# The output product leaves PSUM by ScalarE and is added to x by accumulating DMAs, in place of a VectorE addition

## What was changed

ScalarE copies each unit but (7, 3) from PSUM into one of two slots of a new SBUF buffer, `out_held` (`evict`). GpSimd then issues a DMA from that slot into x_ring that adds to what lies there (`add_out`), and `relu` waits for its landing. TensorE waits for the copy (`out_evicted`) before it writes the banks again. A copy into a slot waits until the DMA before it out of that slot has landed. The 31 VectorE additions are gone. The orders of ScalarE and GpSimd take in the new instructions, some ReLUs move in ScalarE's order, and the stores move with them. The orders of TensorE's and VectorE's other instructions stay.

```diff
+        out_held = sb("out_held", [P, 2, N // 2])
...
+        out_evicted = sems("out_evicted", 4)
...
+            def add_out(b, k, slot):
+                h, pair = k // 2, k % 2
+                after(out_evicted[k], b + 1)
+                after(res_added[k], 16 * b)
+                nc.gpsimd.dma_start(x_half(b, h)[:, half(pair)], out_held[:, slot, :], accum_op=ALU.add
+                                    ).then_inc(res_added[k], 16)
...
             save_theta_lo(3, 1)
+            add_out(0, 2, 0)
             save_phi_lo(3)
             save_level_1_lo(3)
+            add_out(0, 3, 1)
             save_theta_lo(3, 0)
+            add_out(0, 0, 0)
+            add_out(0, 1, 1)
...
+            add_out(5, 2, 1)
+            add_out(6, 2, 0)
+            add_out(6, 3, 1)
+            add_out(6, 1, 0)
+            add_out(6, 0, 1)
+            add_out(7, 2, 0)
+            add_out(7, 1, 1)
+            add_out(7, 0, 0)
...
             make_out(0, 3)
-            pe.wait_ge(res_added[2], 1)
+            pe.wait_ge(out_evicted[2], 1)
             make_out(0, 0)
...
-                    after(res_added[k], b + 1)
+                    after(res_added[k], 16 * (b + 1))
                     src = dst
...
+            def evict(b, k, slot):
+                after(out_made[k], b + 1)
+                nc.scalar.copy(pairs_of(out_held[:, slot, :]), unit(OUT_AT[b][k])).then_inc(out_evicted[k], 1)
...
-            relu(0, 3)
+            evict(0, 2, 0)
+            evict(0, 3, 1)
             relu(0, 2)
             exponentials(2, 3, 1)
             save_theta(3, 0)
+            relu(0, 3)
             save_theta_hi(3, 0)
             exponentials(2, 3, 0)
+            act.wait_ge(res_added[2], 16)
+            evict(0, 0, 0)
             coarse_exponentials(2, 0)
+            act.wait_ge(res_added[3], 16)
+            evict(0, 1, 1)
+            coarse_exponentials(2, 1)
+            relu(0, 0)
             relu(0, 1)
-            relu(0, 0)
-            coarse_exponentials(2, 1)
             coarse_exponentials(2, QUAD)
             exponentials(3, 0, 0)
...
+            act.wait_ge(res_added[0], 96)
+            evict(5, 1, 0)
             scale_gT(7, 3)
             scale_gT(7, 1)
             relu(5, 0)
             scale_gT(7, 2)
+            relu(5, 3)
             relu(5, 1)
             y_exponentials(6)
+            act.wait_ge(res_added[3], 96)
+            evict(5, 2, 1)
             scale_W(6)
-            relu(5, 3)
+            act.wait_ge(res_added[1], 96)
+            evict(6, 2, 0)
             relu(5, 2)
+            y_exponentials(7)
+            act.wait_ge(res_added[2], 96)
+            evict(6, 3, 1)
+            act.wait_ge(res_added[2], 112)
+            evict(6, 1, 0)
             relu(6, 2)
-            y_exponentials(7)
+            scale_W(7)
+            act.wait_ge(res_added[3], 112)
+            evict(6, 0, 1)
             relu(6, 3)
-            scale_W(7)
+            act.wait_ge(res_added[1], 112)
+            evict(7, 2, 0)
             relu(6, 1)
             relu(6, 0)
+            relu(7, 3)
+            act.wait_ge(res_added[0], 112)
+            evict(7, 1, 1)
+            act.wait_ge(res_added[2], 128)
+            evict(7, 0, 0)
             relu(7, 2)
-            relu(7, 3)
             relu(7, 1)
             relu(7, 0)
...
-            def residual(b, k):
-                h, pair = k // 2, k % 2
-                after(out_made[k], b + 1)
-                cols = pairs_of(x_half(b, h)[:, half(pair)])
-                nc.vector.tensor_tensor(cols, unit(OUT_AT[b][k]), cols, ALU.add).then_inc(res_added[k], 1)
...
-            residual(6, 0)
-            residual(7, 2)
-            residual(7, 1)
-            residual(7, 0)
```

More of the change, by code:

```diff
@@ L289, in _ @@
             load_x(3, 0)
+            store(0, 2)
             store(0, 3)
-            store(0, 2)
             load_x(4, 1)
+            store(0, 0)
             store(0, 1)
-            store(0, 0)
             load_x(4, 0)
@@ L304, in _ @@
             load_x(6, 0)
+            store(2, 2)
             store(2, 3)
-            store(2, 2)
             load_x(6, 1)
@@ L310, in _ @@
             load_x(7, 1)
+            store(3, 1)
             store(3, 0)
-            store(3, 1)
             load_x(7, 0)
             store(4, 0)
+            store(4, 3)
+            store(4, 2)
             store(4, 1)
-            store(4, 2)
-            store(4, 3)
             store(5, 0)
+            store(5, 3)
             store(5, 1)
-            store(5, 3)
             store(5, 2)
@@ L325, in _ @@
             store(6, 0)
+            store(7, 3)
             store(7, 2)
-            store(7, 3)
             store(7, 1)
@@ L427, in _ @@
             save_theta_lo(4, 1)
+            add_out(1, 3, 0)
             save_theta_lo(4, 0)
+            add_out(1, 2, 1)
             save_phi_lo(4)
+            add_out(1, 0, 0)
+            add_out(1, 1, 1)
             pair_half(5, 1)
@@ L435, in _ @@
             save_theta_lo(5, 1)
+            add_out(2, 0, 0)
             save_phi_lo(5)
+            add_out(2, 1, 1)
             save_theta_lo(5, 0)
+            add_out(2, 2, 0)
+            add_out(2, 3, 1)
             pair_half(6, 0)
@@ L443, in _ @@
             save_theta_lo(6, 1)
+            add_out(3, 3, 0)
+            add_out(3, 2, 1)
             save_theta_lo(6, 0)
+            add_out(3, 1, 0)
             level_1_phi(6)
+            add_out(3, 0, 1)
             pair_half(7, 1)
@@ L452, in _ @@
             level_1_phi(7)
+            add_out(4, 0, 0)
+            add_out(4, 3, 1)
+            add_out(4, 2, 0)
             save_theta_lo(7, 0)
             save_level_1_lo(7)
+            add_out(4, 1, 1)
+            add_out(5, 0, 0)
+            add_out(5, 3, 1)
+            add_out(5, 1, 0)
+            add_out(5, 2, 1)
[6 more added lines that the diff above has]
+            add_out(7, 0, 0)
         @block.tensor
@@ L638, in _ @@
             make_out(0, 3)
-            pe.wait_ge(res_added[2], 1)
+            pe.wait_ge(out_evicted[2], 1)
             make_out(0, 0)
-            pe.wait_ge(res_added[3], 1)
+            pe.wait_ge(out_evicted[3], 1)
             make_theta(3, 0)
@@ L651, in _ @@
             make_y(1, 0, 2)
-            pe.wait_ge(res_added[0], 1)
+            pe.wait_ge(out_evicted[0], 1)
             scores(3, 0, 0)
@@ L655, in _ @@
             make_y(1, 0, 0)
-            pe.wait_ge(res_added[1], 1)
+            pe.wait_ge(out_evicted[1], 1)
             scores(3, 0, 1)
@@ L690, in _ @@
             make_out(1, 0)
-            pe.wait_ge(res_added[3], 2)
+            pe.wait_ge(out_evicted[3], 2)
             make_out(1, 2)
@@ L697, in _ @@
             make_y(2, 3, 3)
-            pe.wait_ge(res_added[0], 2)
+            pe.wait_ge(out_evicted[0], 2)
             make_y(2, 2, 3)
             make_y(2, 2, 1)
-            pe.wait_ge(res_added[2], 2)
+            pe.wait_ge(out_evicted[2], 2)
             scores(4, 0, 0)
-            pe.wait_ge(res_added[1], 2)
+            pe.wait_ge(out_evicted[1], 2)
             scores(4, 0, 1)
@@ L740, in _ @@
             make_out(2, 1)
-            pe.wait_ge(res_added[0], 3)
+            pe.wait_ge(out_evicted[0], 3)
             make_theta(5, 0)
-            pe.wait_ge(res_added[1], 3)
+            pe.wait_ge(out_evicted[1], 3)
             make_out(2, 2)
@@ L751, in _ @@
             make_y(3, 0, 3)
-            pe.wait_ge(res_added[3], 3)
+            pe.wait_ge(out_evicted[3], 3)
             scores(5, 0, 1)
             make_y(3, 2, 3)
-            pe.wait_ge(res_added[2], 3)
+            pe.wait_ge(out_evicted[2], 3)
             scores(5, 0, 0)
@@ L796, in _ @@
             make_out(3, 0)
-            pe.wait_ge(res_added[3], 4)
+            pe.wait_ge(out_evicted[3], 4)
             make_out(3, 1)
-            pe.wait_ge(res_added[2], 4)
+            pe.wait_ge(out_evicted[2], 4)
             make_y(4, 3, 1)
@@ L804, in _ @@
             make_y(4, 3, 0)
-            pe.wait_ge(res_added[1], 4)
+            pe.wait_ge(out_evicted[1], 4)
             scores(6, 0, 0)
             make_y(4, 1, 1)
-            pe.wait_ge(res_added[0], 4)
+            pe.wait_ge(out_evicted[0], 4)
             make_y(4, 0, 3)
@@ L850, in _ @@
             make_y(5, 2, 1)
-            pe.wait_ge(res_added[0], 5)
+            pe.wait_ge(out_evicted[0], 5)
             scores(7, 0, 1)
@@ L854, in _ @@
             transpose_phi(7)
-            pe.wait_ge(res_added[2], 5)
+            pe.wait_ge(out_evicted[2], 5)
             make_y(5, 1, 0)
@@ L861, in _ @@
             make_y(5, 1, 2)
-            pe.wait_ge(res_added[3], 5)
+            pe.wait_ge(out_evicted[3], 5)
             make_y(5, 0, 2)
@@ L899, in _ @@
             make_y(6, 1, 2)
-            pe.wait_ge(res_added[1], 5)
+            pe.wait_ge(out_evicted[1], 5)
             make_out(5, 1)
-            pe.wait_ge(res_added[0], 6)
+            pe.wait_ge(out_evicted[0], 6)
             make_out(5, 2)
@@ L905, in _ @@
```

(84 more changed lines are left out.)

17 lines of the change are left out of this document (removed).

## The program it belongs to

```python
f = jnp.einsum('bnc,bcs->bns', theta, phi)
f = jax.nn.softmax(f, axis=-2)
y = jnp.einsum('bns,bsc->bnc', f, g_perm)
y = jax.nn.softmax(y, axis=-2)
y = jnp.swapaxes(y, 1, 2).reshape(B, C2, T, V)
y = conv1x1(y, W_w, W_b)
z = y + x
inv = jax.lax.rsqrt(bn_var + eps)
z = (z - bn_mean[None, :, None, None]) * (inv * bn_gamma)[None, :, None, None] + bn_beta[None, :, None, None]
return jax.nn.relu(z)
```

## Baseline

| | us |
|---|---|
| time, median of 3 runs | 300.38 (300.08 to 300.78) |
| span of the profiled execution, slowest core | 298.8 |
| spans of the 8 cores | 292.6 to 298.8 |
| TensorE busy | 276.8 (93%) |
| VectorE busy | 266.0 (89%) |
| ScalarE busy | 201.7 (68%) |
| GpSimd busy | 99.7 (33%) |

### One profiled run, no edit

The page is one execution under the profiler, slowest core; times in us unless marked ns, Lnnn a source line. Parts: engine busy times, 40 slices in busy tenths (PEclk is TensorE's granted clock), DMA queues, the critical chain, the costliest instruction groups (busy, mean ns, idle before and its releaser), DMA issues. The chain is left out here.

```text
span 298.8 us, 3395 instructions; the slowest of 8 cores (292.6 to 298.8 us)
## 1 busy us (share of the span) xinstructions
PE 276.8 (93%) x1016; PEld 185.2 (62%) x1016; DVE 266.0 (89%) x507; ACT 201.7 (68%) x330; POOL 99.7 (33%) x99
## 2 busy tenths in 40 slices
PE   7979797989989989999899979999999897999993
PEld 7757485747755667567555658666765575555551
DVE  0556859998999999999999998999999999999952
ACT  1338779569659647995498926896589438970674
POOL 1039991605033262332653171364524300000000
PEclk9999979999999999999999997999999999999998
DMA  5599000000005600055002730026300000151255
GB/s 151 163 281 319 18 2 0 2 1 0 0 2 202 234 4 1 0 192 217 32 0 82 251 110 0 1 112 219 111 0 0 2 0 0 55 213 66 110 219 219
DMA packets 10354, 26.83 MB, mean 90 GB/s; under 512 B 1504, under 2 KB 2144, under 8 KB 10336
## 3 DMA queue, kind: packets, MB, share of 16 engines
q1 hardware_dynamic: 9216, 26.22, 25.1%
q10 hardware_dynamic: 1120, 0.40, 0.6%
HBM read 13.51 MB, written 13.11 MB: 89 GB/s over the span
## 5 line engine op out<-in xcount | busy, mean ns | idle before, releaser
L520 PE MATMUL banks<-probs,gT_scaled 100*128 100x400 f32 (+1 forms) x256 | 91.5, 501 | 1.1 <-DVE probs L1387 1.0
L1015 ACT ACTIVATE probs<-banks,neg_max 125x800 f32<-125x800 f32 x64 | 58.8, 922 | 36.1 <-DVE neg_max L1312 34.0
L520 PEld LDWEIGHTS banks<-probs,gT_scaled 100*128 100x128 f32 (+1 forms) x256 | 47.8, 189 | 35.9 <-issue 4.0
L1387 DVE SCALAR_TENSOR_TENSOR probs<-pair_probs,ratio,probs 100x800 f32<-100x800 f32 x64 | 68.0, 1087 | 0.0
L512 PE MATMUL banks<-theta_hi,phi_hi 128*125 128x400 f32 x128 | 54.1, 422 | 8.7 <-DVE y_sb L1396 3.8
L535 PE MATMUL banks<-y_sb,Ww_scaled 128*128 128x400 f32 x128 | 46.3, 503 | 2.0 <-ACT theta L1002 1.0
L475 PE MATMUL banks<-x_ring,tw_sb 128*128 128x400 f32 x128 | 45.8, 502 | 1.6 <-ACT probs L1015 1.0
L513 PE MATMUL banks<-theta_lo,phi_hi 128*125 128x400 f32 x128 | 44.7, 349 | 0.0
L514 PE MATMUL banks<-theta_hi,phi_lo 128*125 128x400 f32 x128 | 44.7, 349 | 0.0
L382 POOL TENSOR_TENSOR theta_lo<-theta,theta_hi 128x800 fp32r<-128x800 f32 x14 | 28.9, 2066 | 47.2 <-ACT theta_hi L1007 47.1
L343 POOL TENSOR_TENSOR pair_sums<-x_ring 128x800 f32<-128x800 f32 x14 | 26.1, 1872 | 38.2 <-DMA x_ring<-in_x 38.2
(11 more groups left out here) (69 smaller groups left out, 301.7 us busy)
## 6 DMA issues: line engine op xcount, KB each, us to landing
x_ring<-in_x SPq DMA_DIRECT2D x32, 400.0 KB, 4.8
out<-x_ring SPq DMA_DIRECT2D x32, 400.0 KB, 2.5
tw_sb<-in_theta_wT ACTq DMA_DIRECT2D x1, 128.0 KB, 6.3
gw_sb<-in_g_wT ACTq DMA_DIRECT2D x1, 128.0 KB, 7.8
Ww_sb<-in_W_wT ACTq DMA_DIRECT2D x1, 128.0 KB, 8.2
tb_sb<-in_theta_b ACTq DMA_DIRECT2D x1, 0.5 KB, 8.8
gb_sb<-in_g_b ACTq DMA_DIRECT2D x1, 0.5 KB, 9.2
bn<-in_bn_params ACTq DMA_DIRECT2D x1, 5.0 KB, 7.8
```

What stands on the lines that cost most here:

```text
L520: nc.tensor.matmul(banks[:, Y_AT[b][c], 0:CW], gT_scaled[0:rows(t), b % 2, t * P:(t + 1) * P], probs[0:rows(t), b % 2, t, chunk(c)], start ...
L1015: nc.scalar.activation(pairs_of(probs[0:WL, b % 2, t, half(h)]), score_ps(b, t, h)[0:WL], ACT.Exp, bias=neg_max[0:WL, b % 2, t:t + 1], acc ...
L1387: nc.vector.scalar_tensor_tensor(out=probs[0:WK, b % 2, t, half(h)], in0=pair_probs[0:WK, b % 2, t // 2, half(h)], scalar=ratio[0:WK, b % ...
```

## On the chip

New time over old: 1.1663, so slower.

The changed kernel takes **351.29 us** (349.06 to 351.69), against 300.38 before: ratio 1.1663, 95% interval 1.1555 to 1.1771, so 51 us slower. The forecast was 308 (298 to 318). Some executions had cores at a lower granted clock throughout than the others and took longer: a median counts all executions, while ratios and comparisons of spans use only those executions and cores where that was not so.

The account below looks back on a forecast made before the run. VectorE and TensorE were taken to bound the kernel upstream, the chain of product, addition, ReLU and store its end. The sum 300.4 - 5 + 14 = 309 led to a forecast of 308 us, range 298 to 318.

Parts of the forecast that it names:

- VectorE and TensorE bound the kernel upstream: Before the end: both engines bound the kernel together, VectorE busy 39.8 of 40 us, TensorE 38.8.
- VectorE's relief gains some 5 us net: Upstream: 30 us of additions leave VectorE, only TensorE's gaps, perhaps 10 us, count; 5 us taken as gained.
- Part of the gain is lost where ScalarE waits for a slot: Upstream: ScalarE, in order, waits for a buffer slot, losing part of perhaps 10 us; 5 us stay gained.
- A DMA of this kind lands in 4 to 5.5 us: Each accumulating DMA: reading two streams and writing one was estimated to take 4 to 5.5 us.
- the 5 to 7 of the sum: Each unit: 5 to 7 us from a copy's start to its landing, where the addition took 1.
- The end pays 10 to 18 us, 14 in the middle: At the end: last ReLU starts at about 305 to 313 us against 295.0, so 10 to 18 us more.
- four landings: At the end: ScalarE's order ties seven more copies over two slots into a chain of about four landings.
- The other side: Whole run: relief worth 15 us in all, landings under 4.5 us, about 296 us; faster was given 0.18.
- second term: Ahead of the end: the 5 us taken off the 300.4 us in the sum, as VectorE's relief.

Follow-up runs that it names:

- copies alone: Changed kernel with ScalarE's 31 copies kept, each ReLU right behind its copy reading x alone, no accumulating DMA issued or waited for: 316.73 us, ratio 1.0553.
- DMAs that no engine waits for: Changed kernel with each ReLU right behind its copy, then a DMA adding the x_ring unit onto itself; only the store waits for it: 338.74 us, ratio 1.1274.
- run 47: Not a run label: the text reads "the same run 47 us", the changed kernel's plain loads and stores at 47 us of one engine per MB.

## Looking back

### Why the prediction was wrong

**The outcome.** The change made the kernel 51 us slower (300.4 to 351.3, ratio 1.166), where 308 was forecast, within 298 to 318. The direction was right, the size was not.

**Main cause.** The accumulating DMAs stand between each output product and its ReLU, store and ring slot. With the same copies and the ReLUs in the same places, but no DMA and nothing waiting for one, the kernel took 308.8 us where the kernel before took 301.8 on that chip; the mean span over 8 cores was 304.5 us, against 345.2 with the DMAs and 295.5 before. So some 41 of the 50 us of mean span come from the DMAs and what waits for them: 29.5 us ahead of the last softmax (the second softmax of batch 7) and 11.2 us after it. In the changed kernel ScalarE stood idle for landings 30.9 us ahead of that softmax and 11.0 after it, in the mean over 8 cores, which is about the same. The DMAs act on two paths, and the first is the limit in the changed kernel.

- *ScalarE's fixed order.* On the slowest core ScalarE stood 40 us (24.9 before ReLUs, 15.4 before copies) until a DMA had landed, and the exponentials behind those instructions stood too. Behind the waits for batch 0's last two ReLUs, VectorE waited 5.85 us for an exponential of the coarse levels and TensorE 4.25 us for the banks that exponentials free. Batch 3, which uses no reloaded x, started its exponentials at 108.3 us with these waits, at 101.7 with the same orders and no DMA, and at 100.5 to 101.1 in three more kernels without the waits for these ReLUs: copies alone, DMAs that no engine waits for, and ReLUs moved five instructions later.
- *The turn of the x ring.* x of batch b + 4 is loaded only after batch b's store, and the store only follows the landing. From the end of a product to its store's issue took 4 to 6 us before, in the mean of each of the batches 0 to 3, and 10 to 12 after (slowest core). Moving ReLUs five instructions later cut ScalarE's waits before them to 8.5 us, yet the time rose by some 15 us, to 365.0 and 366.4 in the executions compared: TensorE stood 12.4 us for sums of an x that had been loaded late. In the changed kernel it stood, from 60 us on and in the mean over 8 cores, only 0.2 us for such sums and 0.6 us for anything that GpSimd makes, so there neither the turn nor GpSimd's order was what held it. With batches 4 to 7 made not to need their own x for theta and the sums, the same later ReLUs saved about 10 us instead (spans of 332 to 334 us against 340 to 346). DMAs that nobody but the store waited for still cost 21 us of mean span over copies alone, half of it ahead of the last softmax and only from batch 4 on; that run alone doesn't tell the turn from the DMAs' traffic or from GpSimd's order.

With the ring's turn taken off the path alone, the changed kernel stayed at 349.6 us; that edit costs the kernel before 8.5 us by itself, so the change still cost 40 us. An exact division of the 29.5 us isn't shown, since removing one path leaves the other as the limit. The other 9 us of mean span came without any DMA: 5 with VectorE's additions gone and the ReLUs in the copies' places, 4 more with the copies and the ReLUs' own places.

**Step by step.**

1. *VectorE and TensorE bound the kernel upstream; VectorE's relief gains some 5 us net.* Wrong, and this is the step that failed: it put the waits for landings ahead of the last softmax at less than the gain, and they took 30.9 us of ScalarE. The start of the last softmax moved from 280.7 to 316.7 us, 36 later and not 5 earlier. The relief gained nothing either: with the 31 additions gone and no more work for ScalarE (but its ReLUs moved, and freeing the banks), the mean span was 300.6 us against 295.5. Its VectorE busy time fell by 15 us only, from 266.0 to 250.9; of the other 15, 7 are the merges of the softmaxes' levels, which read two SBUF operands and took 1.20 us for 1.09 in the mean.
2. *Part of the gain is lost where ScalarE waits for a slot.* The prediction named the mechanism, but only for slots, and as a deduction from a gain. Slots were the cheaper half: DMAs with only the slot waits took 341.3 us, without any engine waiting 338.7, with the ReLUs waiting as well 351.3. The ReLUs' waits ahead of other batches' exponentials were not followed outside of the end, and the ring not at all.
3. *A DMA of this kind lands in 4 to 5.5 us.* Right: median 4.9 us (3.9 to 7.0), with 0.82 for the copy and 0.87 for the issue. From a copy's start to its ReLU's went 6.5 us at the first unit and 7.5 at the last, so near the upper end of the 5 to 7 of the sum and above it. The Trainium skill, DMA: Bandwidth & Descriptors, section "Anatomy of one DMA — SWDGE (gpsimd) path", fits a DMA issued by GpSimd by 2.0 us plus its bytes over 436 GB/s; worked out from that for 400 KB the estimate is 2.9 us, and the measured 4.9 decides.
4. *The end pays 10 to 18 us, 14 in the middle.* Right in size: from the last softmax to the end took 14.8 us before and 28.5 after, 13.7 more, some 2.5 of them without any DMA. The kind of chain was right too, its links were partly others. Forecast were four landings, of units (5, 2), (6, 3), (6, 0) and (7, 0). After the last softmax the copies of (6, 1), (7, 2) and (7, 0) waited, and all three use the first slot, so the chain went through the landings of (5, 2), (6, 2), (6, 1), (7, 2) and (7, 0): five, of 4.0 to 6.4 us each. With the last copy at 335.72 and its issue at 336.84, the last ReLU started at 343.24. That a count of landings too low and 5 to 7 us for each met 13.7 is in part luck.
5. *The other side: 296, if the relief were worth 15 us and the landings were short.* Neither came true.

The sum, 300.4 for the kernel before, - 5 ahead of the last softmax and + 14 after it, failed in its second term: it should have read about + 36. A latency in an in-order queue was charged at the end, where nothing stands behind it, and not in the middle, where the exponentials of later batches stand behind it.

### What to carry to other kernels

When an operation of 1 us becomes a transfer of 5 to 7, count who stands behind each instruction that waits for it, in every stage and not only in the last: in an in-order engine it's the next batches' work. Then follow the buffer it lands in round to its next load; here a later store makes the load of x four batches on later. Move the waiting instruction later only after checking that the buffer's turn has room: here five instructions later meant 15 us more.

An engine that is 89% busy needn't be a gain waiting to be had. Take its work away with nothing put in its place, and with the other engines' orders as they are, as one run, before building what shall replace it.

### What the runs showed of the hardware

- VectorE's merges (two SBUF inputs, 100 x 800) took 1.04 us whenever no GpSimd compute instruction overlapped them and up to 3.1 us when one did. Over 8 cores, 115 of 512 merges overlapped one by over 0.1 us before (mean 1.22 us) and 185 after (mean 1.52); in the kernel with VectorE's relief alone, without any accumulating DMA, 204 did (mean 1.41). Taking work from VectorE thus moved merges onto GpSimd's work, and 7 of the 30 us came back. The Trainium skill, SBUF — State Buffer, section "Who interferes with whom", says that a VectorE instruction with two SBUF inputs contends with a GpSimd instruction that reads SBUF; the traces agree.
- The packets of the accumulating DMAs took the DMA engines longer per byte: 12.70 MB in 19.7% of 16 engines' 347 us is 86 us of one engine per MB, the plain loads and stores of the same run 47 us (26.22 MB in 22.0%).

```profile
q1 hardware_dynamic: 9216, 26.22, 22.0%
q0 software_dynamic: 4464, 12.70, 19.7%
```

- TensorE's granted clock was 0.52 for the 6 us that followed an idle 4.25 us, and matmuls took 0.54 us apiece there, where they take 0.34 at full clock. So this stall cost more than its own length. Over the whole run the core's mean granted clock was 0.937, against 0.985 before, and TensorE's busy time rose from 276.8 to 289.1 us with the same instructions.
